# Time mixing in a two-block transformer kernel: one bounded exponential for the output, other orders of TensorE and VectorE work

## What was changed

The output's maximum is dropped. Instead of two exponentials against `mo = max(k + tf, mx)`, there is one, `exp(k + tf - mx)`, held to at most 2^64, and the old `num` and `den` are added with weight one. The first column of `mx` is a copy of its second. GpSimd keeps one subtraction and adds the numerator. TensorE runs the output projection and the key projection ahead of the last four unit pairs, the value and receptance projections behind them, and the transposes of the output last; the first unit pairs come behind the transposes of `xc`. VectorE forms `xm` (the residual of the mixer) ahead of `xo` (that of the feed-forward part). There are 8 relu buffers.

```diff
--- before.py
+++ after.py
@@ -42,6 +42,7 @@
 NEG = -1.0e30
 SCALE = 1.0 / RANK ** 0.5
 TINY_MX = -1.0e38
+BIGGEST = 2.0 ** 64
 GATE_MIN = 0.25
 TWO_BF16_ONES = 0x3F803F80
 BLOCKS = B * NB
@@ -1566,18 +1567,17 @@
     mx = sb("mx", [D, T + 1])
     num = sb("num", [D, T + 1])
     den = sb("den", [D, T + 1])
-    arg = sb("arg", [D, 4, T])
-    ex = sb("ex", [D, 4, T])
-    mo = sb("mo", [D, T])
+    arg = sb("arg", [D, 3, T])
+    ex = sb("ex", [D, 3, T])
+    unit = sb("unit", [D, T])
     e2v = sb("e2v", [D, T])
-    n1, n2 = sb("n1", [D, T]), sb("n2", [D, T])
-    d1 = sb("d1", [D, T])
+    fv = sb("fv", [D, T])
     numer, denom, recd = sb("numer", [D, T]), sb("denom", [D, T]), sb("recd", [D, T])
     thr = sb("thr", [D, T])
     ry, y = sb("ry", [D, T]), sb("y_t", [D, T])
     h2 = sb("h2", [D, T])
     units = sb("s_mlp", [P, T])
-    RR = 4
+    RR = HP
     r = [sb(f"relu{k}", [P, T]) for k in range(RR)]
     xg = [sb(f"xg{p}", [D, T]) for p in range(2)]
     xo = sb("xo", [D, T])
@@ -1603,12 +1603,12 @@
     xg_ready, xo_ready, xo_turned, yo_ready, stored = sem("t_xg"), sem("t_xo"), sem("t_xo_turned"), sem("t_yo"), sem("t_stored")
     passed = sem("t_passed")
 
-    MX, ARG1, MO, ARG3, DEN, E2V, NUM, N2, DENOM, REC, NUMER, RY = range(1, 13)
+    MX, ARG1, FIRST_MX, ARG2, DEN, DENOM, FV, E2V, NUM, REC, RY = range(1, 12)
     CH = RY
-    ARG0, ARG2, D1, N1 = range(1, 5)
-    PCH = N1
-
-    YO0, XO0, STORED0, USED0 = 1, 1, 32, 4
+    ARG0, NUMER = range(1, 3)
+    PCH = NUMER
+
+    YO0, XO0, STORED0, USED0 = 1, 1, 32, HP
     RSTEPS = 4
     EXPS = 3
     before, now = slice(0, T), slice(1, T + 1)
@@ -1659,7 +1659,6 @@
 
             fetch(0)
             pool.memset(hp[:, 0:1], 0.0).then_inc(init_done, 1)
-            pool.memset(mx[:, 0:1], TINY_MX).then_inc(init_done, 1)
             pool.memset(num[:, 0:1], 0.0).then_inc(init_done, 1)
             pool.memset(den[:, 0:1], 0.0).then_inc(init_done, 1)
 
@@ -1678,19 +1677,15 @@
             for s in range(-1, B + 1):
                 front, mix, mid = s + 1 < B, 0 <= s < B, s >= 1
                 if mix:
-                    pool.wait_ge(scan_chain, CH * s + MX)
+                    pool.wait_ge(scan_chain, CH * s + FIRST_MX)
                     pool.tensor_tensor(arg[:, 0, :], mx[:, before], mx[:, now], ALU.subtract).then_inc(pool_done, 1)
-                    pool.wait_ge(scan_chain, CH * s + MO)
-
-                    pool.tensor_tensor(arg[:, 2, :], mx[:, before], mo[:], ALU.subtract).then_inc(pool_done, 1)
                 if mid:
                     rstd_of(1, s - 1)
                 if mix:
-                    pool.wait_ge(ex_ready, EXPS * s + 3)
-                    pool.wait_ge(scan_chain, CH * s + DEN)
-                    pool.tensor_tensor(d1[:], ex[:, 2, :], den[:, before], ALU.mult).then_inc(pool_done, 1)
                     pool.wait_ge(scan_chain, CH * s + NUM)
-                    pool.tensor_tensor(n1[:], ex[:, 2, :], num[:, before], ALU.mult).then_inc(pool_done, 1)
+                    if s >= 1:
+                        pool.wait_ge(scan_chain, CH * (s - 1) + RY)
+                    pool.tensor_tensor(numer[:], fv[:], num[:, before], ALU.add).then_inc(pool_done, 1)
                 if front:
                     rstd_of(0, s + 1)
                 if mid:
@@ -1732,20 +1727,18 @@
                 if mid:
                     pe.wait_ge(xm_ready, s)
                     turn(O, lambda n: xm[other][:, cols(n)], tokens_filled[1])
-                if end:
-                    pe.wait_ge(yo_ready, s - 2 + YO0)
-                    add_units(range(0, 3))
                 if front:
                     pe.wait_ge(xc_ready, s + 2)
                     turn(PA, lambda n: xc[other][:, cols(n)], tokens_filled[0])
                 if end:
-                    add_units(range(3, 4))
+                    pe.wait_ge(yo_ready, s - 2 + YO0)
+                    add_units(range(0, 2))
                 if mid:
                     pe.wait_ge(xn_ready[1], s)
                     wait(pe, s_ready, s - 1)
                     turn(S, lambda n: xn[1][:, n, :], turned[1])
                 if end:
-                    add_units(range(4, 6))
+                    add_units(range(2, 4))
                 if mid:
                     pe.wait_ge(h_ready[1], s)
                     pe.matmul(S, Win2[:].rearrange("p q m -> p (q m)"), h2[:], start=True, stop=True).then_inc(s_filled, 1)
@@ -1753,8 +1746,6 @@
                     pe.wait_ge(xn_ready[0], s + 2)
                     wait(pe, h_ready[0], s + 1)
                     turn(PB, lambda n: xn[0][:, n, :], turned[0])
-                if end:
-                    add_units(range(6, HP))
                 if mix:
                     pe.wait_ge(y_ready, s + 1)
                     wait(pe, xn_ready[1], s)
@@ -1762,19 +1753,21 @@
                 if front:
                     pe.wait_ge(h_ready[0], s + 2)
                     if mix:
-                        pe.wait_ge(scan_chain, CH * s + N2)
+                        pe.wait_ge(scan_chain, CH * s + E2V)
                         pe.wait_ge(th_ready, s + 1)
                     project(0, K)
                 if end:
-                    pe.wait_ge(xo_ready, s - 1)
-                    turn(O2, lambda n: xo[:, cols(n)], xo_turned)
+                    add_units(range(4, HP))
                 if front:
                     project(1, V)
                     project(2, R)
+                if end:
+                    pe.wait_ge(xo_ready, s - 1)
+                    turn(O2, lambda n: xo[:, cols(n)], xo_turned)
 
             pe.sem_inc(xo_turned, XO0)
             pe.sem_inc(relu_used, USED0)
-            pe.wait_ge(init_done, 4)
+            pe.wait_ge(init_done, 3)
             steps(pe, step)
 
         @block.scalar
@@ -1803,9 +1796,8 @@
                     act.wait_ge(s_ready, s - 1)
                     relu(range(0, 1))
                 if mix:
-                    act.wait_ge(pool_done, PCH * s + ARG2)
-                    act.wait_ge(scan_chain, CH * s + ARG3)
-                    act.activation(ex[:, 2:4, :], arg[:, 2:4, :], ACT.Exp).then_inc(ex_ready, 1)
+                    act.wait_ge(scan_chain, CH * s + ARG2)
+                    act.activation(ex[:, 2, :], arg[:, 2, :], ACT.Exp, bias=col("tf")).then_inc(ex_ready, 1)
                 if mix:
                     act.wait_ge(kvr_filled, 3 * s + 3)
                     act.activation(thr[:], R, ACT.Tanh, scale=0.5).then_inc(th_ready, 1)
@@ -1849,11 +1841,11 @@
 
         @block.vector
         def _(dve):
-            dve.memset(mo[:], 1.0).then_inc(init_dve, 1)
+            dve.memset(unit[:], 1.0).then_inc(init_dve, 1)
             dve.wait_ge(init_dve, 1)
-            dve.tensor_scalar(tdB[:], mo[:], col("ntd"), None, ALU.mult).then_inc(init_dve, 1)
+            dve.tensor_scalar(tdB[:], unit[:], col("ntd"), None, ALU.mult).then_inc(init_dve, 1)
             dve.wait_ge(init_dve, 2)
-            dve.wait_ge(init_done, 4)
+            dve.wait_ge(init_done, 3)
 
             def norm_stats(k, b):
                 dve.wait_ge(tokens_filled[k], b + 1)
@@ -1880,13 +1872,18 @@
                     wait(dve, ex_ready, EXPS * s)
                     link(dve.tensor_tensor(arg[:, 1, :], K, mx[:, now], ALU.subtract))
 
-                    link(dve.scalar_tensor_tensor(mo[:], K, col("tf"), mx[:, before], ALU.add, ALU.max))
-                    after(MO)
-                    link(dve.scalar_tensor_tensor(arg[:, 3, :], K, col("tf"), mo[:], ALU.add, ALU.subtract))
+                    link(dve.tensor_copy(mx[:, 0:1], mx[:, 1:2]))
+                    after(FIRST_MX)
+                    link(dve.tensor_tensor(arg[:, 2, :], K, mx[:, before], ALU.subtract))
                 if mix:
                     dve.wait_ge(ex_ready, EXPS * s + 2)
                     link(dve.tensor_tensor_scan(den[:, now], ex[:, 0, :], ex[:, 1, :], 0.0, ALU.mult, ALU.add))
+                    dve.wait_ge(ex_ready, EXPS * s + 3)
+                    after(DEN)
+                    link(dve.scalar_tensor_tensor(denom[:], ex[:, 2, :], BIGGEST, den[:, before], ALU.min, ALU.add))
                     dve.wait_ge(kvr_filled, 3 * s + 2)
+                    wait(dve, pool_done, PCH * s)
+                    link(dve.scalar_tensor_tensor(fv[:], ex[:, 2, :], BIGGEST, V, ALU.min, ALU.mult))
                     link(dve.tensor_tensor(e2v[:], ex[:, 1, :], V, ALU.mult))
                     after(E2V)
                     link(dve.tensor_tensor_scan(num[:, now], ex[:, 0, :], e2v[:], 0.0, ALU.mult, ALU.add))
@@ -1899,37 +1896,30 @@
                         dve.wait_ge(tokens_filled[0], s)
                     dve.scalar_tensor_tensor(xc[1 - par][:], PA, mod0[:, GATE0, one(s + 1)], xT[:, s + 1, :],
                                              ALU.mult, ALU.add).then_inc(xc_ready, 1)
-                if mix:
-                    dve.wait_ge(ex_ready, EXPS * s + 3)
-                    link(dve.tensor_tensor(n2[:], ex[:, 3, :], V, ALU.mult))
```

(18 more changed lines are left out.)

## The program it belongs to

```python
def _wkv(time_decay, time_first, k, v):
    td = -jnp.exp(time_decay); tf = time_first
    def step(carry, kv):
        num, den, mx = carry
        ck, cv = kv
        max_out = jnp.maximum(mx, ck + tf)
        e1 = jnp.exp(mx - max_out)
        e2 = jnp.exp(ck + tf - max_out)
        out = (e1 * num + e2 * cv) / (e1 * den + e2)
        max_st = jnp.maximum(mx + td, ck)
        e1s = jnp.exp(mx + td - max_st)
        e2s = jnp.exp(ck - max_st)
        return ((e1s * num + e2s * cv, e1s * den + e2s, max_st), out)
k = k_in @ Wk
v = v_in @ Wv
r = jax.nn.sigmoid(r_in @ Wr)
return r * _wkv(time_decay, time_first, k, v) @ Wo
# feed-forward part
s = jnp.einsum('btd,dm->btm', x, Win) + bin_
h = jax.nn.relu(s[..., None] * W1 + b1)
g = jnp.einsum('btmh,mh->btm', h, W2) + b2
out = jnp.einsum('btm,md->btd', g, Wout) + bout
```

## Where the time went without the edit

| | before |
|---|---|
| median of 3 runs | 883.25 us (881.26 to 885.95) |
| profiled execution, its own time | 883.53 us |
| span of its trace | 881.8 us |
| busy: TensorE, VectorE, ScalarE, GpSimd | 704.4, 564.0, 426.3, 265.4 us |
| last stage: first and last running-maximum scan start | 675.8 and 834.9 us |
| 752 to 776 us: busy TensorE, VectorE, ScalarE, GpSimd | 19.44, 20.06, 14.70, 14.58 of 24.00 us |
| granted TensorE clock in that window | 1.00 |

### Profiler output for the unedited kernel

How to read it: one execution, slowest core, us unless ns; L and a number is a source line. 1 busy time by engine, 2 the same in 40 slices (tenths; PEclk the granted TensorE clock), 3 DMA queues, 4 the chain that set the end, 5 groups by cost and what they waited for, 6 DMA issues and landing times. The chain is left out here.

```text
span 881.8 us, 14380 instructions
## 1 busy us (share of the span) xinstructions
PE 704.4 (80%) x4297; PEld 407.0 (46%) x4328; DVE 564.0 (64%) x1214; ACT 426.3 (48%) x788; POOL 265.4 (30%) x372
## 2 busy tenths in 40 slices
PE   3447999999987999999666689877855577878876
PEld 3224565656554666665356534444532233333332
DVE  4347787877774777772168588444434778888870
ACT  0101667676754666667433222444432236666665
POOL 5403213121210303000154257000014466666440
PEclk9986999999997999999856599998886669999999
DMA  5023231313131222200070011221110000000000
GB/s 111 18 96 108 78 105 59 99 61 102 59 99 36 76 83 79 69 30 2 11 255 1 0 38 53 64 59 50 48 43 12 13 12 24 25 24 21 13 15 24
DMA packets 42605, 47.92 MB, mean 54 GB/s; under 512 B 7008, under 2 KB 35568, under 8 KB 42544
## 3 DMA queue, kind: packets, MB, share of 16 engines
q1 hardware_dynamic: 38000, 42.65, 15.4%
q0 software_dynamic: 2496, 4.42, 1.7%
q10 hardware_dynamic: 2048, 0.05, 0.2%
HBM read 30.83 MB, written 15.88 MB: 53 GB/s over the span
## 5 line engine op out<-in xcount | busy, mean ns | idle before, releaser
L888 DVE TENSOR_REDUCE nmax<-ps 128x4 f32<-128x512 f32 (+2 forms) x192 | 196.4, 1041 | 79.1 <-PE ps L609 40.6
L817 ACT ACTIVATE PR<-ps 128x512 f32<-128x512 f32 x320 | 172.6, 598 | 64.1 <-PE ps L633 41.7
L607 PE MATMUL ps<-Ks,Qs 72*128 72x384 bf16 (+3 forms) x512 | 116.0, 313 | 15.7 <-DMA Ks<-qk_parts 12.4
L629 PE MATMUL ps<-Qs,Ks 75*128 75x512 bf16 (+3 forms) x512 | 111.0, 300 | 9.0 <-issue 7.4
L652 PE MATMUL ps<-PR,Vg 128*32 128x512 f32 (+3 forms) x1024 | 77.7, 445 | 3.6 <-issue 3.6
L1725 PE MATMUL ps<-relu,Wc 128*128 128x512 f32 x128 | 66.8, 628 | 14.3 <-ACT relu L1794 13.7
L609 PE MATMUL ps<-mask,identb 128*128 128x128 bf16 (+1 forms) x322 | 77.3, 240 | 0.0
L607 PEld LDWEIGHTS ps<-Ks,Qs 72*128 72x128 bf16 x512 | 45.3, 101 | 51.2 <-issue 24.5
L1656 POOL DMA_INDIRECT back<-sorted_out,pos_i x32 | 33.7, 1054 | 110.6 <-POOLq L1088 102.1
L629 PEld LDWEIGHTS ps<-Qs,Ks 75*128 75x128 bf16 x512 | 45.0, 98 | 28.2 <-issue 9.0
L652 PEld LDWEIGHTS ps<-PR,Vg 128*32 128x32 f32 x1024 | 31.0, 111 | 47.0 <-issue 41.8
(11 more groups left out here) (268 smaller groups left out, 1431.0 us busy)
## 6 DMA issues: line engine op xcount, KB each, us to landing
Qs<-qk_parts SPq DMA_DIRECT2D x96, 96.0 KB
Ks<-qk_parts SPq DMA_DIRECT2D x96, 96.0 KB
qk_parts<-part SPq DMA_DIRECT2D x16, 384.0 KB, 3.2
sorted_in<-zeros_m SPq DMA_DIRECT2D x4, 660.0 KB, 8.3
tin<-sorted_in SPq DMA_DIRECT2D x40, 66.0 KB, 1.8
sorted_out<-tout SPq DMA_DIRECT2D x20, 128.0 KB, 1.8
x_in<-in_L_attn_x_dram SPq DMA_DIRECT2D x8, 256.0 KB, 2.7
out_dram<-y_out SPq DMA_DIRECT2D x8, 256.0 KB, 2.3
```

Of the source, the lines that this page charges most:

```text
L607: pe.matmul(banks[:, k, j, :], Qs[par][0:STACK, h, ib * P:(ib + 1) * P], Ks[par][0:STACK, h, 0:n], start=(j == 0), stop=False, skip_group_ ...
L629: pe.matmul(bank[:, at:at + T - jb * P], Ks[par][0:MAX_ROW + NPART, h, jb * P:(jb + 1) * P], Qs[par][0:MAX_ROW + NPART, h, jb * P:T], star ...
L817: act.activation(dst, src, ACT.Exp).then_inc(exp_done, 1)
L888: dve.tensor_reduce(dst, banks, AX_X, ALU.max, negate=True).then_inc(max_taken, 1)
```

## On the chip

The edit cost 2.7% of the run time.

The changed kernel takes 907.38 us (905.56 to 909.12, 4 runs) against 883.1 us in the same comparison for the kernel before: a ratio of 1.0272, 95% interval 1.0237 to 1.0306. It is slower by 24.3 us. The profiled execution took 907.16 us, its trace spans 905.4 us.

The account below looks back on a forecast made before the run. In-order queues in the last stage were taken to decide: 4.3 + 1.3 + 0.7 - 2.2 = +4.1 us per step, +20.5 for five, -2 at the end: 883.25 + 20.5 - 2 = 902 us; stated 901, range 889 to 911.

Parts of the forecast that it names:

- in-order queues decide: In the last stage, time mixing, the order of work in the engines' in-order queues decides the outcome; other stages keep their time.
- The key projection nearer to its input: TensorE, each full step: key projection no longer behind the last two unit products, 2.6 us after its input becomes 0.4, 2.2 gained.
- The next maximum scan 4.3 us later against the key projection: VectorE, each full step: `xo` waits 3.4 us for four unit products, takes 0.9 us with signals, and delays the scan.
- The first exponential about 2 us later against that scan: ScalarE, each full step: output copy stands ahead of the next step's first exponential; about 2 us later, 1.3 us counted.
- The rest of the way from that scan to the next batch's normalized input: Bounded sums ahead of the numerator scan and a waiting first subtraction, mostly offset by GpSimd's saving: 0.7 us left per step.
- Per full step 4.1 us: Each of five steps that end one batch and start another: 4.3 + 1.3 + 0.7 - 2.2 = +4.1 us, together +20.5 us.
- The first two steps: Last stage, steps where no batch ends: the forecast counted no change, only five full steps and the last steps.
- The end, forecast 2 us shorter: Last steps of the last stage, with no projections following and a shorter output chain: about 2 us returned.
- The way to the other side: If unit products ran in TensorE's idle time and the scan did not queue behind `xo`: 1.8 us per step saved, 874 us; faster 0.07.
- GpSimd's share: GpSimd loses two of three full-width products, 1.27 us each, ahead of its normalization work; counted with 2.2 us in the faster case.

## Review

### Why the prediction of 901 us, slower, came out as 907.4 us

The main cause of the 24 us is that work of the next batch stands, in three in-order lists, behind work of an old batch that the change moved late. TensorE now runs the last four unit products, the value and receptance projections and the transposes of the output behind the key projection. VectorE's `xo` (the feed-forward residual) waits for the unit products and the next maximum scan stands behind `xo`; ScalarE's output copy waits for the output transposes and the next three exponentials stand behind that copy. With the scan and all three exponentials put ahead of those two, and nothing else changed, the kernel took 876.5 us instead of 907.4; with TensorE's old list put back, 891.1 us; with the old arithmetic put back and the new orders and buffers kept, 908.8 us, so that the loss needs nothing of the new arithmetic.

Step by step:

- That in-order queues decide was right, and so was the reading of the busy times as no limit: VectorE and GpSimd had 23 and 24 us less to do by their busy times, and the kernel became slower.
- The key projection nearer to its input, 2.2 us forecast: the distance from the start of `hp` (the normalized input) to the start of the projection went from 3.35 to 1.02 us, 2.3 us gained.
- The next maximum scan 4.3 us later against the key projection, because VectorE's `xo` stands ahead of it and waits for four unit products: from the projection's start to the scan it was 2.0 us and became 6.2, 4.2 us lost. Eight matmuls took 3.60 us, by the forecast 3.4.
- The first exponential about 2 us later against that scan, because ScalarE's output copy stands ahead of it: 1.98 us became 3.65, 1.7 us lost, where 1.3 had been counted.
- The rest of the way from that scan to the next batch's normalized input, 0.7 us forecast for the sums that now stand ahead of the numerator scan, was too small. From the scan to `hp` it was 17.3 us and became 20.2: 2.9 us, where 2.0 (1.3 and 0.7) stood in the sum. The term that was not in it is TensorE's clock: the engine waited 7.9 us for `xc` (the next batch as it enters the stage), the granted clock fell to 0.50, and the transposes of `xc` took 1.11 us instead of 0.66 and the four unit matmuls behind them 3.02 us instead of 1.9 (the second numbers are from a run in which unused products filled that wait). These units stand ahead of the transposes for the other norm, so ScalarE came late to the second normalization: its inputs were there at 788.04, it started at 789.40. With the wait so filled the clock stayed at 1.00, from the scan to `hp` it took 19.1 us, a step took 1.1 us less and the kernel 901.5 us.
- Per full step 4.1 us forecast, 4.5 us measured (22.7 us for five, 20.5 forecast). This term carried the result.
- The first two steps, where no batch ends, had been given no change. They took 41.3 us instead of 46.2. The gain is the new arithmetic's: the old arithmetic with the new orders took 46.1 us there, the new arithmetic with TensorE's old list 41.4. What in it makes the gain was not taken apart.
- The end, forecast 2 us shorter, is 5.5 us longer. This step failed. The reason given, a shorter output chain, was true: `y_t`, which the output projection reads, started 14.5 us after the last scan instead of 17.7. But the output projection in the changed kernel's list of TensorE stands behind two unit products and the first feed-forward matmul; the two products took 3.62 us after a wait of 5.5 us (granted clock 0.66 from 865 to 875 us), and the projection started at 19.6 us instead of 18.7; and behind it the last four unit products, `xo` and its transposes now stand ahead of the transposes of `xm`, which came at 25.4 us instead of 20.5. Of the 5.5 us, 4.9 are there already, and the rest of the end takes 27.0 us instead of 26.4. That is read from the trace, and these places are not shown to be the cause: with TensorE's old list put back the end still took 52.2 us, by another way. There the transposes of `xm` came at 23.1 us and the rest took 29.1, with the granted clock down to 0.58 in part of it. What made the end longer stays open; with the scan and all three exponentials moved, the clock stayed at 1.00 in it, and from the start of the last key projection to the end it took 51.2 us, 58.6 in the changed kernel and 48.8 before.
- The way to the other side, 874 us if the scan did not queue behind `xo`, named a condition that is not enough. Its 1.8 us a step are also less than the 2.2 us of the key projection, to which GpSimd's share was to be added, and no working joins them. With the scan alone ahead of `xo` the kernel took 906.9 us: the exponentials still stood behind the output copy. Two of them moved as well gave 902.5 us, and all three 876.5 us, with steps 1.2 us shorter than before (21.3 and 22.5 us).

So 18.5 us were forecast, of which +20.5 in the full steps and -2 at the end; measured in the traces are +22.7, +5.5, -4.9 in the first steps and +0.3 ahead of the stage, together 23.6 us. That the total came so near is luck in part: the 7.5 us by which the end was missed are mostly made up by the 4.9 us in the first steps, which were not foreseen either. (The sum gave 902 us; 901 was stated.)

Open: with TensorE's list put back the five steps are still 6.8 us longer than before and the end 5.3 us. The longer way to the numerator scan (7.26 us after the maximum scan instead of 5.65) and a granted clock of 0.93 in most of its windows are seen there, but how they share that time was not run, nor what the new arithmetic, the 8 buffers and the order of the two residuals do alone with the old list.

### What to carry to other kernels

When a piece of work is moved later in one engine's list, look in every other list for what waits for it and for what stands behind that waiter; a step is only free when the last of these places is free, and here the first two of three repairs gave 0.5 us (not clear of the spread) and 4.3 us, and the third 26: first VectorE's next scan ahead of the waiting residual, then ScalarE's first two exponentials ahead of its output copy, then the last exponential. Move the waiter behind the next step's critical work in each list at once, and do not judge such a repair one place at a time. The Trainium skill, "Perfetto Trace Analysis", section "Optimization Strategy", advises to find the gaps of the engine to be improved and what unblocks them; followed here for VectorE it names the 5.04 us ahead of the residual `xo`, and the run that removed just that gap shows it reappearing, 4.83 us, ahead of the denominator scan.

### What the runs showed of the hardware

Unused matmuls made the kernel faster. While TensorE waited 7.89 us for `xc` in the changed kernel, its granted clock fell to 0.50, which is 1.2 of 2.4 GHz, and the first work behind the wait ran at that level. By windows of the changed kernel, inside the wait and just behind it:

```profile
780.00:782.00 2.00, 0.00 (x0) 0.00 (x0) 1.92 (x5) 0.46 (x1) 0.00 (x0) 0.50 0.00 0
...
784.00:786.00 2.00, 2.00 (x5) 1.05 (x4) 1.14 (x8) 1.51 (x5) 1.59 (x3) 0.50 0.00 0
```

With 7.13 us of unused products in the wait the clock stayed at 1.00 and the kernel took 5.9 us less. That an idle TensorE is throttled to the lower of two levels and released by activity is what the Trainium skill, "TensorE: Matmul & The Clock Gate", Part 1, "What's actually happening", states; the windows agree.

The denominator scan took 1.74 us in the kernel before and 1.23 us in the changed one, for the same shape. In the kernel before it started at 770.69, while GpSimd's second subtraction ran from 770.07 to 771.34; in the changed kernel GpSimd is idle then. The sum for the denominator in the kernel before shows the same between its own executions: the first, begun with GpSimd idle, took 0.66 us, and the other seven, each begun less than 0.1 us behind a product on GpSimd, took 1.74 us:

```profile
686.41 0.66 DVE L1909 TENSOR_TENSOR denom<-d,ex 128x512 f32<-128x512 f32 x1
...
770.07 1.27 POOL L1685 TENSOR_TENSOR arg<-mx,mo 128x512 f32<-128x512 f32 x1 [0.34 <-DVE mo L1883]
...
770.69 1.73 DVE L1888 TENSOR_TENSOR_SCAN den<-ex 128x512 f32<-128x512 f32 x1
...
778.75 1.26 POOL L1693 TENSOR_TENSOR n<-ex,num 128x512 f32<-128x512 f32 x1
778.82 1.74 DVE L1909 TENSOR_TENSOR denom<-d,ex 128x512 f32<-128x512 f32 x1
```

With the old arithmetic in the new orders the subtraction was over before the scan began, and the scan took 1.23 us (timeline of that run):

```profile
831.44 1.28 POOL L1685 TENSOR_TENSOR arg<-mx,mo 128x512 f32<-128x512 f32 x1 [0.34 <-DVE mo L1881]
...
833.69 1.23 DVE L1886 TENSOR_TENSOR_SCAN den<-ex 128x512 f32<-128x512 f32 x1 [1.54 <-ACT ex L1799]
```

So the 0.5 us belong to the overlap and not to the arithmetic. The Trainium skill, "SBUF — State Buffer", section "SBUF: two separate sides", says that a VectorE operation with two SBUF inputs and a GpSimd operation that reads SBUF take one port pair as an exclusive lock, so that the later one waits for the earlier one's end. The trace agrees to about 0.1 us: the scan's overlap, from 770.69 to 771.34, is 0.65 us and it was 0.51 us longer, and the sum's, from 778.82 to 780.01, is 1.19 us and it was 1.08 us longer. Eight such scans and seven such sums make some 12 us (an estimate from these differences) of the 22.7 us by which VectorE's busy time fell.
